# Splitting the last batch tile of a recommendation tower into two parts

**Profiler page.** The page is one execution under the profiler, slowest core; times in us unless marked ns, Lnnn a source line. Parts: engine busy times, 40 slices in busy tenths (PEclk is TensorE's granted clock), DMA queues, the critical chain, the costliest instruction groups (busy, mean ns, idle before and its releaser), DMA issues.

```text
span 103.4 us, 3328 instructions
## 1 busy us (share of the span) xinstructions
PE 93.9 (91%) x1462; PEld 76.6 (74%) x1462; DVE 46.7 (45%) x95; ACT 50.3 (49%) x80; POOL 69.7 (67%) x70
## 2 busy tenths in 40 slices
PE   4929999999999999999699999999994799999991
PEld 4816788888788888887366699879882699877970
DVE  0059789997897997931002300440018000317221
ACT  4088795994995994930700534243420624212220
POOL 2777877878778778777777777777777777720000
PEclk9995799999999999999999999999999999999999
DMA  1899997999988769322122222221121221220000
GB/s 22 200 349 391 334 223 279 307 312 288 369 279 273 248 198 329 113 54 57 51 57 59 68 62 51 59 57 51 51 57 51 57 51 51 57 57 0 0 0 1
DMA packets 6814, 14.40 MB, mean 139 GB/s; under 512 B 2064, under 2 KB 2320, under 8 KB 6800
## 3 DMA queue, kind: packets, MB, share of 16 engines
q1 hardware_dynamic: 4608, 9.97, 30.0%
q0 software_dynamic: 2048, 4.20, 14.7%
q10 hardware_dynamic: 144, 0.03, 0.1%
HBM read 14.19 MB, written 0.00 MB: 137 GB/s over the span
## 4 chain that ended last, share of the span: by engine, by line
POOL 65%; issue 19%; PE 6%; DMA 4%; DVE 2%; POOLq 1%; ACT 0%; DVEq 0%
POOL emb L218 65%; PE gram_ps L627 3%; DMA emb<-table_rows,rows_at 2%; PE mlp_ps L636 2%; DMA ids_sb<-ids 2%; POOLq L58 1%; DVE turned L279 1%; PE gram_ps L499 1%; PE block_ps L622 1%; DVE weighed L321 0%; ACT pairs L437 0%; PE gram_ps L601 0%; DVE rows_at L230 0%; DVE turned L280 0%; DVE turned L285 0%
## 5 line engine op out<-in xcount | busy, mean ns | idle before, releaser
L218 POOL DMA_INDIRECT emb<-table_rows,rows_at x64 | 69.0, 1079 | 20.8 <-issue 19.2
L243 DVE TENSOR_SCALAR onehot<-folded,row_of 128x512 fp32r<-128x512 f32 x40 | 17.3, 494 | 3.6 <-ACT folded L342 3.6
L499 PEld LDWEIGHTS gram_ps<-feats_t 128*27 128x27 f32 x1024 | 10.8, 104 | 6.8 <-issue 2.7
L361 ACT COPY feats_t<-block_ps 128x512 f32<-128x512 f32 x15 | 9.1, 607 | 13.1 <-PE block_ps L490 13.1
L499 PE MATMUL gram_ps<-feats_t 128*27 128x27 f32 x1024 | 13.1, 192 | 1.0 <-ACT feats_t L355 0.9
L465 PE MATMUL gram_ps<-onehot,table_hi 128*128 128x512 f32 x40 | 12.0, 419 | 1.9 <-ACT table_hi L366 1.9
L475 PE MATMUL gram_ps<-onehot,table_lo 128*128 128x512 f32 x40 | 11.8, 419 | 0.0
L251 DVE TENSOR_TENSOR table_lo<-table,table_hi 128x1024 fp32r<-128x1024 f32 x9 | 10.9, 1216 | 0.0
L335 ACT CAST table_hi<-table 128x1024 fp32r<-128x1024 f32 x9 | 9.5, 1054 | 2.6 <-DMA table<-tbl 2.6
L279 DVE STREAM_TRANSPOSE turned<-gram_ps 128x672 f32<-128x672 f32 x4 | 3.5, 882 | 15.8 <-PE gram_ps L499 15.8
L465 PEld LDWEIGHTS gram_ps<-onehot,table_hi 128*128 128x128 f32 x40 | 7.1, 188 | 3.7 <-ACT table_hi L366 2.2
(11 more groups left out here) (76 smaller groups left out, 120.4 us busy)
## 6 DMA issues: line engine op xcount, KB each, us to landing
table<-tbl SPq DMA_DIRECT2D x9, 512.0 KB, 4.6
hot_ids_all<-hot_ids SPq DMA_DIRECT2D x10, 256.0 KB, 5.4
emb<-table_rows,rows_at POOLq DMA_INDIRECT x64, 3.5
w_sb<-w SPq DMA_DIRECT2D x4, 256.0 KB, 5.3
table<-tbl SPq DMA_DIRECT2D x2, 256.0 KB, 4.7
w_sb<-w SPq DMA_DIRECT2D x1, 512.0 KB, 4.6
dense_sb<-dense SPq DMA_DIRECT2D x1, 256.0 KB, 6.5
b_sb<-b SPq DMA_DIRECT2D x1, 128.0 KB, 4.4
```

What stands on the lines that cost most here:

```text
L218: nc.gpsimd.indirect_dma_start(emb[:, k, :], None, table_rows, bass.IndirectOffsetOnAxis(ap=rows_at[:, k:k + 1], axis=0),).then_inc(rows_i ...
L243: nc.vector.tensor_scalar(onehot[v][:, c, :], folded[v][:, :], 0.5, row_of[:, c:c + 1], ALU.subtract, ALU.is_equal).then_inc(onehots_set, 1)
L361: nc.scalar.copy(*block(r)).then_inc(act_blocks, 1)
L499: last = nc.tensor.matmul(gram_ps[t % 2][SUB * s:SUB * s + FEATS, half, FEATS * i:FEATS * (i + 1)], one, one, start=True, stop=True)
```

**Timings so far.**

| what | before |
|---|---|
| time, median of 3 | 107.38 us (106.04 to 108.28) |
| profiled execution: its own time | 105.25 us |
| profiled execution: span | 103.4 us |
| granted TensorE clock, mean | 0.984 |
| PE busy / PE weight loads busy | 91% / 74% |
| GpSimd busy | 67% |
| chain that ended last | GpSimd issue of the gathers (L218) 65% of the span |

**Reference program.**

```python
e = jnp.stack([tbl_0[ids[:, 0]], ..., tbl_25[ids[:, 25]]], axis=1)
combined = jnp.concatenate([e, r_dense_x[:, None, :]], axis=1)        # 512 x 27 x 128
interact = jnp.einsum('bfd,bgd->bfg', combined, combined)
z = interact[:, _TRIU_I, _TRIU_J]                                     # 512 x 351
h = jnp.concatenate([z, r_dense_x], axis=1)                           # 512 x 479
h = jnp.maximum(h @ W_top1 + b_top1, 0.0)                             # 512
h = jnp.maximum(h @ W_top2 + b_top2, 0.0)                             # 256
y = h @ W_top3
```

**Change tried.** The last tile is cut into two parts of 64 samples (part 0 has rounds 12 and 13, part 1 rounds 14 and 15). Each part is transposed in blocks of two features by sixteen samples, packed into 27x7 columns, and turned back in two transposes. Layer 1 then runs with two weight sets (for the even and the odd feature of a block) on 64 samples: 16 matmuls for each part. Layer 2 keeps its weights stationary and makes its output with hidden units on partitions; layer 3 becomes matmuls with the weight column stationary. The biases and layer 3's weights come in transposed copies as well, and `part_w1` (1 MB) is loaded anew. The warming transposes are gone, rounds 12 to 14 and tile 2's layers stand in another order, and the result is stored in three transfers.

```diff
+PARTS = 2
+PART = P // PARTS
+FOLDS = SUB // HALF_SUB
+PART_REACH = (REACH + 1) // FOLDS
+PART_WIDE = (WIDE + FOLDS - 1) // FOLDS
+PART_SPLIT = 12
+PART_K = (PART_SPLIT * PART_REACH, (FEATS - PART_SPLIT) * PART_REACH)
...
+            sp.dma_start(b2_t_sb[:, :], b2_t).then_inc(biases_in, 16)
+            sp.dma_start(w3_t_sb[:, :], w3_t).then_inc(biases_in, 16)
+            sp.dma_start(part_w1_sb[:, :, :, :], part_w1).then_inc(part_w1_in, 16)
...
+            for h in range(PARTS):
+                sp.wait_ge(part_y_ready, h + 1)
+                sp.dma_start(out[P * LAST + PART * h:P * LAST + PART * (h + 1), :].rearrange("p n -> n p"),
+                             part_y[:, h, :]).then_inc(stored, 16)
...
+            def turn_part(h):
+                dve.wait_ge(grams_up, TILE_ROUNDS * LAST + (TILE_ROUNDS // PARTS) * (h + 1))
+                if h > 0:
+                    dve.wait_ge(part_packed[1], h)
+                first = FEATS // FOLDS
+                nc.vector.transpose(part_turned_blocks(0, first), part_grams(h, 0, first)
+                                    ).then_inc(part_first_turned, 1)
+                nc.vector.transpose(part_turned_blocks(first, 1), part_grams_round(h))
+                nc.vector.transpose(part_turned_blocks(first + 1, PART_WIDE - first - 1),
+                                    part_grams(h, 1, PART_WIDE - first - 1)).then_inc(part_turned_ready, 1)
...
+            turn_part(0)
+            layer3(2)
+            back_part(0)
+            part_last_block(1)
+            part_layer1(0)
+            part_last_block(3)
+            turn_part(1)
+            back_part(1)
+            part_layer2(0)
+            part_layer1(1)
+            part_layer3(0)
+            part_layer2(1)
+            part_layer3(1)
...
+            empty_block(12)
             pack(2)
-            empty_block(12)
             back(2)
-            layer1(2)
+            layer1(2, 0, 2)
             empty_block(13)
+            layer1(2, 2, N1)
+            pack_part(0)
             empty_block(14)
...
+            back_part(0)
+            part_last_block(0)
+            part_last_block(2)
+            part_layer1(0)
+            pack_part(1)
+            back_part(1)
+            part_layer2(0)
+            part_layer1(1)
+            part_layer2(1)
...
+            gram_round(12)
             back(2)
-            gram_round(12)
-            layer1(2)
+            layer1(2, 0, 2)
             turn_block(13)
+            layer1(2, 2, N1)
+            gram_round(13)
             layer2(2)
-            gram_round(13)
             turn_block(14)
-            keep_warm(WAIT_WARM)
-            gram_round(14)
-
-
-            keep_warm(WAIT_WARM)
...
+            def part_layer1(h):
+                for c in range(2):
+                    pe.wait_ge(part_pairs_ready[c], h + 1)
+                    for n in range(N1):
+                        for f in range(FOLDS):
+                            up = nc.tensor.matmul(part_h1_ps[h][n], part_w1_sb[0:PART_K[c], c, f, P * n:P * (n + 1)],
+                                                  part_pairs_t[0:PART_K[c], c, :, f, :], start=False,
+                                                  stop=(c == 1 and f == FOLDS - 1), skip_group_check=True)
...
+            def part_layer2(h):
...
+                    for m in range(HID2 // P):
+                        up = nc.tensor.matmul(part_h2_ps[m], w2_sb[:, n, P * m:P * (m + 1)], part_h1[:, n, :],
+                                              start=(k == 0), stop=(k == N1 - 1))
...
+            def part_layer3(h):
...
+                    up = nc.tensor.matmul(part_y_ps, w3_t_sb[:, m:m + 1], part_h2[:, m, :], start=(m == 0),
+                                          stop=(m == HID2 // P - 1))
...
+            part_dense(0)
+            part_back(0, 0)
+            part_back(0, 1)
+            gram_round(14)
+            last_turn(0)
+            last_turn(1)
+            part_layer1(0)
+            pe.wait_ge(h2_ready, LAST)
+            last_turn(2)
+            last_turn(3)
             for n in range(BLOCK):
...
                 last = products(LAST, range(j, j + ROUND // BLOCK))
             last.then_inc(grams_up, 1)
...
+            part_dense(1)
+            part_layer2(0)
+            part_back(1, 0)
+            part_back(1, 1)
+            part_layer1(1)
+            part_layer3(0)
+            part_layer2(1)
+            part_layer3(1)
```

More of the change, by code:

```diff
@@ L51, with tower @@
 WAIT_WARM = 8
-def tower(nc, ids, hot_ids, dense, hot_tables, table_rows, w1, b1, w2, b2, w3, out):
+def tower(nc, ids, hot_ids, dense, hot_tables, table_rows, w1, part_w1, b1, w2, b2, b2_t, w3, w3_t, out):
     f32, f32r, i32 = mybir.dt.float32, mybir.dt.float32r, mybir.dt.int32
@@ L93, in tower @@
         weighed = sb("weighed", [P, HID2])
-        y_all = sb("y_all", [P, TILES])
+        y_all = sb("y_all", [P, TILES - 1])
+        part_turned = sb("part_turned", [P, PART_WIDE, SUB])
+        part_pairs = sb("part_pairs", [P, FEATS, PART_REACH])
+        part_pairs_t = sb("part_pairs_t", [P, 2, GROUP, FOLDS, HALF_SUB])
+        part_h1 = sb("part_h1", [P, N1, PART])
+        part_h2 = sb("part_h2", [P, HID2 // P, PART])
+        part_y = sb("part_y", [1, PARTS, PART])
+        part_w1_sb = sb("part_w1_sb", [P, 2, FOLDS, HID1])
+        b2_t_sb = sb("b2_t_sb", [P, HID2 // P])
+        w3_t_sb = sb("w3_t_sb", [P, HID2 // P])
         w1_sb = sb("w1_sb", [P, K1, HID1])
@@ L112, in tower @@
         h2_ps = mlp_ps[:, 0:HID2 // P, :].rearrange("p k n -> p (k n)")
-        last_back_ps = [back_ps[0:CHUNK, 0, :], block_ps[0][0:CHUNK, 0:P], block_ps[1][0:CHUNK, 0:P]]
-        last_h1_ps = [gram_ps[TILES % 2][:, n // 2, P * (n % 2):P * (n % 2 + 1)] for n in range(N1)]
+        spare, first_half = gram_ps[TILES % 2], gram_ps[(TILES - 1) % 2][:, 0, :]
+        part_back_ps = [[spare[:, c, 0:P] for c in range(2)],
+                        [block_ps[c][:, 0:P] for c in range(2)]]
+        part_h1_ps = [[(first_half, back_ps[:, 0, :])[n // 2][:, PART * (n % 2):PART * (n % 2 + 1)] for n in range(N1)],
+                      [(back_ps, mlp_ps)[n // 2][:, 0, PART * (n % 2):PART * (n % 2 + 1)] for n in range(N1)]]
+        part_h2_ps = [spare[:, m, 2 * P:2 * P + PART] for m in range(HID2 // P)]
+        part_y_ps = first_half[0:1, 2 * P:2 * P + PART]
         row_of_set, ident_blank, ident_set = sem("row_of_set"), sem("ident_blank"), sem("ident_set")
@@ L139, in tower @@
         h2_up, h2_ready, y_ready = sem("h2_up"), sem("h2_ready"), sem("y_ready")
[L140 to L143, removed]
+        part_first_turned, part_turned_ready = sem("part_first_turned"), sem("part_turned_ready")
+        part_packed = [sem(f"part_packed{c}") for c in range(2)]
+        part_alone_packed = sem("part_alone_packed")
+        part_back_up = [sem(f"part_back_up{c}") for c in range(2)]
+        part_pairs_ready = [sem(f"part_pairs_ready{c}") for c in range(2)]
+        part_h1_up, act_part_h1, dve_part_h1 = sem("part_h1_up"), sem("act_part_h1"), sem("dve_part_h1")
+        part_h2_up, act_part_h2, dve_part_h2 = sem("part_h2_up"), sem("act_part_h2"), sem("dve_part_h2")
+        part_y_up, part_y_ready = sem("part_y_up"), sem("part_y_ready")
+        part_w1_in = sem("part_w1_in")
         stored = sem("stored")
@@ L151, in block @@
             return dst, block_ps[r % 2][:, :].rearrange("d (b f) -> d b f", f=COLD)
-        last_block_ps = [block_ps[0], block_ps[1], gram_ps[TILES % 2][:, 0, :], gram_ps[TILES % 2][:, 1, :]]
+        last_block_ps = [block_ps[0], block_ps[1], gram_ps[TILES % 2][:, 0, :], mlp_ps[:, 0, :]]
         def last_block(n):
@@ L173, in pairs_of, with part_grams, part_grams_round, part_turned_blocks @@
                             [list(whole.ap[0]), [SUB + 1, n], [SUB, REACH]]))
+        def part_grams(h, first, count):
+            bank = gram_ps[LAST % 2][:, h, 0:HALF_SUB * FEATS].rearrange("p (j g) -> p g j", g=FEATS)
+            return bank[:, first:first + FOLDS * count, :].rearrange("p (c f) j -> p c f j", f=FOLDS)
+        def part_grams_round(h):
+            bank = gram_ps[LAST % 2][:, h, 0:HALF_SUB * FEATS]
+            return bass.AP(bank.tensor, bank.offset + FEATS - 1,
+                           [list(bank.ap[0]), [1, 1], [1 - FEATS, FOLDS], [FEATS, HALF_SUB]])
+        def part_turned_blocks(first, count):
+            return part_turned[:, first:first + count, :].rearrange("p c (f j) -> p c f j", f=FOLDS)
+        def part_pairs_of(first, last):
+            whole = part_turned[:, :, :]
+            n = last - first
+            return (part_pairs[:, 2 * (first - 1):2 * (last - 1), :].rearrange("p (a b) k -> p a b k", b=2),
+                    bass.AP(whole.tensor, whole.offset + (SUB + 2) * first - 1,
+                            [list(whole.ap[0]), [SUB + 2, n], [1, 2], [SUB, PART_REACH]]))
         engines = ctx.enter_context(nc.Block())
@@ L201, in _ @@
             sp.dma_start(w3_sb[:, :], w3.to_broadcast((P, HID2))).then_inc(biases_in, 16)
```

(166 more changed lines are left out.)

**Effect.** The edit cost 8.7% of the run time.

| what | before | after |
|---|---|---|
| time, median of 4 | 107.24 us (106.04 to 108.28) | 116.64 us (115.12 to 122.52) |
| ratio of the times | | 1.087 (95% interval 1.076 to 1.098) |
| profiled execution: its own time / span | 105.25 / 103.4 us | 115.12 / 113.3 us |
| PE busy / PE weight loads busy | 91% / 74% | 89% / 74% |
| chain that ended last | POOL 65% | PE 51%, POOL 25%, DMA 10% |

The kernel is slower by 8.7%, or 9.9 us of the span. Two of the four runs after (117.65 and 122.52 us) had a lower mean granted clock (0.968 and 0.921) and are left out of the ratio. Two slices of the page after show a hole that the kernel before does not have. TensorE's digits fall to 5 and 1 (40 equal slices of 2.8 us, busy share in tenths; the hole lies in the slices from 42 to 48 us). Behind it the granted clock falls to 5 and 8 tenths.

The account below looks back on a forecast made before the run. The gathers were taken to pace the kernel until 92.8 us, leaving the change only the ending: 2.0 us lost up to the last grams, then 7.9 us against 7.7, sum +2.2, so 109.5 us, range 105.6 to 112.2.

Parts of the forecast that it names:

- the end of the kernel to grow by 2.2 us: Ending: 2.0 us lost up to the last grams, then 7.9 us against 7.7 before; slower by over 2% had chance 0.5.
- the change can act only on the 10.6 us behind the last gather: Whole kernel: only VectorE's turn, layer 1 (2.68 us) and layer 2 (2.01 us) behind the last gather could change.
- the gathers pace the kernel until the last one lands at 92.8 us: Stretch ahead of the ending: the gathers were taken to set the kernel's pace until 92.8 us.
- The price of a pass: Matmuls of the ending: 0.06 us if columns set it, 0.11 if the weight load does; 0.09 taken, between the two.
- The load's record of 192 ns: Weight load before the change: 192 ns at a spacing of 0.11 us, read as pointing to the load.
- the close gram passes: Gram matmuls: passes 0.012 us apart with 27 columns loaded, read as pointing to a fast load.
- The loss there was put at 2.0 us: Up to the last grams: part 0's work ahead of the last turns makes them end near 95.9 instead of 93.9.
- 7.9 was forecast: Behind the grams: turning back 0.65, layer 1 2.9, layer 2 with waits 1.5, 0.7 for the rest, among others; 7.7 before.
- 0.7 for the rest: Behind the grams: 0.7 us for all that follows turning back, layer 1 and layer 2.
- The prediction's own sum at 0.11 us a pass: Whole kernel: the time would be 112 us if a pass kept its price of 0.11 us.

**Why the prediction missed.**

The prediction gave 109.5 us with 112.2 as the upper end, since it expected the end of the kernel to grow by 2.2 us; the measured time was 116.64 us. The direction was right. The main cause of the miss is a cost that it did not price at all: the new 1 MB weight transfer. It made the first gram (the first of the 27x27 products) 5.13 us late. Put alone into the old kernel, it made that one 5.0% slower (interval 3.9 to 6.1%), with the first gram 4.46 us late. The rest is the new ending, which grew by 4.69 us instead of 2.2; without the transfer the new kernel was 4.3% slower than the old (3.5 to 5.1%).

**The step that the change can act only on the 10.6 us behind the last gather failed.** The transfer of `part_w1` is issued at 38.95 us, while the table lookups run, and takes 9.1 us. Its queue and that of the gathers run on the same 16 DMA engines (29.7% and 12.6% of their time over the span). From issue to landing, the gathers that GpSimd worked on between 36 and 48 us took, before, after, and in the new kernel without the transfer:

```profile
DMA to landing us min/median/max: 2.5/2.8/4.8
```

```profile
DMA to landing us min/median/max: 4.3/5.8/9.5
```

```profile
DMA to landing us min/median/max: 2.5/3.1/5.7
```

The one that took 9.5 us brings the last rows of block 5 (the sixth of the sixteen rounds). TensorE transposes them, its turn of the block, at a fixed place in the middle of the lookups. The waits of TensorE between 36 and 56 us in the new kernel (who waited, for whom, us in total, times, longest) name it:

```profile
PE block_ps L608 <- DMA emb<-table_rows,rows_at: 3.8, 1, 3.8
```

Block 5 was turned at 47.77 instead of 44.09 us (+3.68), and the granted clock was then 0.56, near the lower of its two levels (1.2 and 2.4 GHz), for 3.5 us: from that turn to the first gram it took 7.29 us instead of 5.84 (+1.45). Together 5.13 us. The Trainium skill, page "DMA: Bandwidth & Descriptors", section "Queues, rings and completion order", says that each DMA engine takes turns between its queues a packet at a time. The new kernel's trace does not show such turns throughout: between 42 and 45 us the gathers' queue moved 3 packets and the plain transfers' queue 506 (before, 85 and 25), so the gathers all but stood still there. Whether their packets already stood in the queue is not shown. That the transfer holds the gathers back is shown by adding it and by leaving it out; how it does so stays open, and no run issued it at another time.

**The step that the gathers pace the kernel until the last one lands at 92.8 us failed too.** Had they been the limit, a lag at 50 us would have been absorbed. In the old kernel, between 49.9 and 93 us, TensorE waited for ScalarE's copies and packing of its own results (3.4 us in all) and for one gather only, the last:

```profile
PE back_ps L519 <- ACT pairs L395: 2.3, 1, 2.3
...
PE gram_ps L601 <- DMA emb<-table_rows,rows_at: 0.2, 1, 0.2
```

It needed 38.94 us from the first gram to the turn of block 14, and 39.02 in the new kernel, so the lag did not shrink. The gathers were only just ahead: in the new kernel without the transfer, whose gathers were issued some 0.7 us later by then (52.12 against 51.42 us for the first of block 8), TensorE waited 1.34 us for one at 59.75 us. The old kernel's chain, two thirds of it GpSimd's issue of the gathers, hid that TensorE set the pace, since at the very end TensorE (with its warming transposes) and the last gather were ready nearly together, and the chain names only the one that came later. With the transfer alone added, the old kernel's span grew by 5.2 us (4.46 at the first gram, and 1.29 more in a later fall of the clock, less 0.55 in the ending), although its last gather was issued at 89.56 us, no later than before (90.32).

**The price of a pass: the mechanism was seen, the size was taken too low.** The prediction asked whether 64 columns or the load of 128 weight columns sets a pass, and took 0.09 us, between 0.06 and 0.11. Measured: 0.111. With 32 columns instead of 64 the eight passes still took 0.89 us, so it is the load. The other way round, layer 3 loads a single weight column for the same 64, and its four passes together show

```profile
108.61 0.38 PE L767 MATMUL gram_ps<-part_h,w_t_sb 128*1 128x64 f32 x4
```

with 0.218 us for one record, so they start (0.38 - 0.218) / 3 = 0.054 us apart. The load's record of 192 ns before the change pointed the right way; the close gram passes, which load 27 columns, did not. The Trainium skill, page "TensorE: Matmul & The Clock Gate", section "LDWEIGHTS (loading the stationary operand)", says that a load's time goes by its columns and not by its rows; its formula gives 107 ns for 128. The spacing of the passes agrees, with 0.111 us a pass for 84 as for 105 rows, while the load's own record is longer, 192 ns. For the gram passes the section's formula would give an estimate of 22 ns; 64 of them took 0.74 us, about 0.012 each, so for those the measurement decides.

**The ending, term by term.** From the turn of block 14 to the end of the last grams it took 7.50 us instead of 5.07: part 0's layer 1, 32 passes, stands ahead of the last turns. The loss there was put at 2.0 us and was 2.43. It would have been larger had the warming transposes stayed, two rows of 1.04 and 1.09 us in the old kernel's 5.07. Behind the grams it took 10.24 us, where 7.9 was forecast and 7.66 was needed before. Of these 2.3 us, 1.5 are the 72 passes there at 0.111 instead of 0.09, and 0.7 are layer 3 and the last hand-overs, which took 1.4 us where the forecast had 0.7 for the rest. The store fell from 1.80 to 1.48 us. The growth is 2.43 + 2.58 - 0.32 = 4.69 us. With half of layer 1's passes left out the ending was 3.8 us shorter (15.43 against 19.22), so the passes lie on the path that ends last. The prediction's own sum at 0.11 us a pass was 112 us; the new kernel without the transfer comes to 107.24 x 1.043 = 111.9.

**What to carry to other kernels.**

Price every byte that a change loads at the moment at which it is issued: a transfer that nobody waits for yet can still hold back one that an in-order engine waits for. Halving a tile does not halve the time of its matmuls when each loads a full set of weight columns: here a float32 pass with 128 weight columns cost 0.11 us with 32, 64 or 128 moving columns. And a chain that follows one engine does not show that another has slack; compare the lengths of the stages of the second one.

**What was not expected of the hardware.**

After TensorE's wait of 3.8 us the granted clock fell to 0.56 for 3.5 us, so the wait cost 1.45 us more than itself. In the run whose layer 1 moved 32 columns a pass instead of 64, the clock stood at 0.51 from 97 to 112 us; in the 3.5 us of layer 1 ahead of that, TensorE had been recorded busy without a gap. In the run that left out half of layer 1's passes and kept 64 columns, the ending kept 1.00. The new kernel without the transfer, with 64 columns and all its passes, also shows a fall near its end in its profiled execution (0.50 from 106 us on). So what sets off such a fall stays open.
